# Unread matrix products beside TensorE's waits for its weights, and input statistics gathered half by half

**Profile.** How to read it: one execution, slowest core, us unless ns; L and a number is a source line. 1 busy time by engine, 2 the same in 40 slices (tenths; PEclk the granted TensorE clock), 3 DMA queues, 4 the chain that set the end, 5 groups by cost and what they waited for, 6 DMA issues and landing times.

```text
span 890.1 us, 6343 instructions; the slowest of 8 cores (886.1 to 890.1 us)
## 1 busy us (share of the span) xinstructions
PE 755.9 (85%) x1704; PEld 329.3 (37%) x1704; DVE 673.7 (76%) x959; ACT 542.8 (61%) x634; POOL 410.8 (46%) x194
## 2 busy tenths in 40 slices
PE   0006999989999999999979999989999999999920
PEld 0003444434444443444424444434444444444400
DVE  3673896744999999899974443533899999899995
ACT  0001223324999997899844333415899997799864
POOL 0000000004999997897700000004899997897700
PEclk9999999989999999999988888878999999999975
DMA  8992575205887885049999855616788875049999
GB/s 221 337 329 87 189 217 164 91 0 157 251 248 235 243 239 186 0 135 285 319 295 290 280 177 178 212 47 184 215 243 239 252 236 190 1 140 271 295 337 325
DMA packets 134387, 185.63 MB, mean 209 GB/s; under 512 B 5392, under 2 KB 101200, under 8 KB 134352
## 3 DMA queue, kind: packets, MB, share of 16 engines
q1 hardware_dynamic: 130448, 176.18, 64.9%
q10 hardware_dynamic: 3904, 9.06, 2.6%
HBM read 118.11 MB, written 67.11 MB: 208 GB/s over the span
## 4 chain that ended last, share of the span: by engine, by line
PE 77%; DVE 7%; DMA 5%; SPq 4%; issue 2%; ACT 2%; POOL 2%; DVEq 0%; ACTq 0%; POOLq 0%
PE ps_dw L633 25%; PE ps_conv L613 23%; PE ps_dw L575 19%; PE ps_conv L575 6%; SPq L441 4%; DMA body<-in_x 3%; DVE ps_dw L1081 2%; PE ps_dw L550 2%; DMA x_ring<-in_x 1%; ACT ps_conv L854 1%; POOL x_ring L510 1%; DVE ps_dw L1065 1%; PE ps_dw L613 1%; DVE body L1030 1%; DVE stat_ring L1231 1%
## 5 line engine op out<-in xcount | busy, mean ns | idle before, releaser
L633 PE MATMUL ps_dw<-body,diag 128*128 128x512 f32 x616 | 272.4, 594 | 1.0 <-DVE body L1075 1.0
L613 PE MATMUL ps_conv<-body,w_s 128*128 128x512 f32 x496 | 229.7, 616 | 0.0
L800 ACT ACTIVATE stat_ring<-body,taps 128x1024 f32<-128x1024 f32 x143 | 158.7, 1137 | 27.1 <-DVE body L1030 15.2
L510 POOL TENSOR_TENSOR fin_ring<-fin_ring,stat_ring 128x1024 f32<-128x1024 f32 x66 | 155.9, 2368 | 31.3 <-ACT stat_ring L800 26.3
L633 PEld LDWEIGHTS ps_dw<-body,diag 128*128 128x128 f32 x616 | 115.5, 189 | 147.2 <-issue 145.1
L1081 DVE SCALAR_TENSOR_TENSOR ps_dw<-body,taps,ps_dw 128x1024 f32<-128x1024 f32 x124 | 159.9, 1289 | 4.4
L613 PEld LDWEIGHTS ps_conv<-body,w_s 128*128 128x128 f32 x496 | 95.5, 195 | 127.2 <-issue 110.9
L1251 DVE BATCH_NORM_STATS2 h_stats<-body 128x6 f32<-128x512 f32 x112 | 70.4, 682 | 65.9 <-ACT body L874 65.8
L874 ACT ACTIVATE body<-ps_dw,bias 128x1024 f32<-128x1024 f32 x44 | 48.3, 1114 | 107.8 <-PE ps_dw L575 107.7
L1030 DVE SCALAR_TENSOR_TENSOR body<-ps_conv,neg_beta,x_ring 128x1024 f32<-128x1024 f32 x62 | 77.2, 1282 | 42.8 <-PE ps_conv L613 42.8
L733 ACT ACTIVATE unused<-body,neg_pivot 128x1024 bf16<-128x1024 f32 x64 | 72.6, 1134 | 31.2 <-DVE body L1030 31.2
(11 more groups left out here) (168 smaller groups left out, 728.9 us busy)
## 6 DMA issues: line engine op xcount, KB each, us to landing
x_ring<-in_x SPq DMA_DIRECT2D x40, 1024.0 KB, 8.5
x_dram<-body SPq DMA_DIRECT2D x64, 512.0 KB, 5.0
stat_ring<-in_x SPq DMA_DIRECT2D x24, 1024.0 KB, 6.9
out<-fin_ring SPq DMA_DIRECT2D x36, 512.0 KB, 8.0
fin_ring<-x_dram SPq DMA_DIRECT2D x33, 512.0 KB, 6.3
body<-in_x SPq DMA_DIRECT2D x15, 1024.0 KB, 26.1
body<-x_dram SPq DMA_DIRECT2D x29, 512.0 KB, 8.2
out<-fin_ring ACTq DMA_DIRECT2D x16, 512.0 KB, 5.7
```

The costliest lines, as they stand in the source:

```text
L510: nc.gpsimd.tensor_tensor(part, part, product, ALU.add).then_inc(tap_summed, 1)
L613: mm = pe.matmul(ps[:, n * BANK:(n + 1) * BANK], w2_s[:, i, o * P:(o + 1) * P], rows(i, k * ROWS + 1 + n * BROWS, BROWS), start=i == 0, st ...
L633: mm = pe.matmul(ps[:, n * BANK:(n + 1) * BANK], diag[:, o, m], rows(o, k * ROWS + 1 + dy + n * BROWS, BROWS, 1 + dx), start=m == 0, stop= ...
L800: nc.scalar.activation(grid(tap_part(o, k) if m == 0 else product_buffers[product_buffer[n]]), rows(o, k * ROWS + 1 + dy, ROWS, 1 + dx), A ...
```

**Starting point.**

- median of 3 runs: 917.76 us (896.75 to 923.26)
- the profiled execution, its own time: 892.04 us
- its span, slowest core: 890.1 us (cores 886.1 to 890.1)
- TensorE matmul busy: 755.9 us, 85%
- VectorE busy: 673.7 us, 76%
- ScalarE busy: 542.8 us, 61%
- mean granted TensorE clock of the cores: 0.934 to 0.936
- chain that ended last, TensorE's share: 77%

**Task.**

```python
def _L0_conv_ref(x, w1, b1, w2, b2):
    h = jax.nn.relu(conv1x1(instance_norm(x), w1, b1))
    return jax.nn.relu(conv1x1(instance_norm(h), w2, b2))

def _L1_conv_ref(x, attn_w1, attn_w2, refine_w, refine_b):
    p = jnp.mean(x, axis=(2, 3))
    a = jax.nn.sigmoid(jax.nn.leaky_relu(p @ attn_w1.T, SLOPE) @ attn_w2.T)
    y = depthwise_conv3x3(x * a[:, :, None, None], refine_w) + refine_b
    return jax.nn.leaky_relu(instance_norm(y), SLOPE)

# x is (16, 256, 128, 128) f32; _gn is a group norm of 32 groups
x = x + _L0_conv_ref(_gn(x), ...)
x = x + _L1_conv_ref(_gn(x), ...)
```

**Change tried.** Before the first image's two group means, TensorE waits for the raw weights and for the first half of the last input chunk, then makes three products of 128x128 by 128x512 out of the raw weights; one more stands between the means, and three behind the second. They write `ps_conv[:, 0, 0:512]`, which the first product of conv1 then starts anew. Ahead of conv2 of each image there are four more, after a wait that says that this PSUM area has been read. On VectorE, the input's early entry is now made of 13 chunks in place of 14, and for the first image its two halves are gathered behind the counts of chunk 13 and of chunk 14, where both stood ahead of the count of chunk 15.

```diff
+    X_EARLY = K - 3
...
+            def keep_busy(count):
...
+                for _n in range(count):
+                    pe.matmul(ps_conv[:, 0, 0:BANK], w1_raw[:, 0, 0:P],
+                              w1_raw[:].rearrange("p o c -> p (o c)"), start=True, stop=True)
+
             pe.wait_ge(const_pool, 6)
+            pe.wait_ge(first_weights_loaded, 16 * 2)
+            pe.wait_ge(first_x_loaded[K - 1], 16)
+            keep_busy(3)
             x_mean(0)
+            keep_busy(1)
             x_square(0)
+            keep_busy(3)
             for b in range(B):
                 conv1_phase(b)
+                if b == 0:
+                    pe.wait_ge(h_written, half(0, K - 2, 1))
+                else:
+                    pe.wait_ge(out_ready[1], b * K)
+                keep_busy(4)
                 conv2_phase(b)
...
             def gather(chain, steps, n, stats, last, more):
-                for o in range(HALVES):
-                    step(chain, steps, n, f"early{o}",
-                         lambda: V.bn_aggr(last[:, o, 1:3], stats[:, o].rearrange("p a b -> p (a b)")))
+                gather_half(chain, steps, n, stats, last, 0)
+                gather_half(chain, steps, n, stats, last, 1)
+                gather_sum(chain, steps, n, last, more)
...
             for k in range(K):
-                if k == K - 1:
-                    x_early(0)
                 count_x(0, k)
+                if k == X_EARLY:
+                    dve.wait_ge(x_counted, X_EARLY)
+                    gather_half(x_chain, X_STEPS, 0, x_stats, x_last, 0)
+                if k == X_EARLY + 1:
+                    gather_half(x_chain, X_STEPS, 0, x_stats, x_last, 1)
+                    gather_sum(x_chain, X_STEPS, 0, x_last, 0.0)
```

More of the change, by code:

```diff
@@ L87, in conv_preact_kernel @@
         u_part = sb("u_part", [P, HALVES, 2, K + 2])
-        x_stats = sb("x_stats", [P, HALVES, 2 * EARLY, 6])
-        x_last = sb("x_last", [P, HALVES, 3 + 12 * (K - EARLY)])
+        x_stats = sb("x_stats", [P, HALVES, 2 * X_EARLY, 6])
+        x_last = sb("x_last", [P, HALVES, 3 + 12 * (K - X_EARLY)])
         x_mv = sb("x_mv", [P, HALVES, 2])
@@ L934, in gather, with gather_half, gather_sum @@
             def gather(chain, steps, n, stats, last, more):
-                for o in range(HALVES):
-                    step(chain, steps, n, f"early{o}",
-                         lambda: V.bn_aggr(last[:, o, 1:3], stats[:, o].rearrange("p a b -> p (a b)")))
+                gather_half(chain, steps, n, stats, last, 0)
+                gather_half(chain, steps, n, stats, last, 1)
+                gather_sum(chain, steps, n, last, more)
+            def gather_half(chain, steps, n, stats, last, o):
+                step(chain, steps, n, f"early{o}",
+                     lambda: V.bn_aggr(last[:, o, 1:3], stats[:, o].rearrange("p a b -> p (a b)")))
+            def gather_sum(chain, steps, n, last, more):
                 step(chain, steps, n, "earlysum",
-                     lambda: V.tensor_scalar(last[:, :, 2], last[:, :, 2], float(EARLY * CP), more, ALU.mult, ALU.add))
+                     lambda: V.tensor_scalar(last[:, :, 2], last[:, :, 2], last[:, 0, 0:1], more, ALU.mult, ALU.add))
             def x_early(n):
-                dve.wait_ge(early_const, 2 * HALVES)
-                dve.wait_ge(x_counted, n * K + EARLY)
+                dve.wait_ge(x_counted, n * K + X_EARLY)
                 gather(x_chain, X_STEPS, n, x_stats, x_last, 0.0)
@@ L1037, in write_x1, with entry @@
                     write_x1_half(b, k, o)
-            def entry(stats, last, o, k, n):
-                if k < EARLY:
+            def entry(stats, last, early, o, k, n):
+                if k < early:
                     return stats[:, o, 2 * k + n, :]
-                at = 3 + 6 * (2 * (k - EARLY) + n)
+                at = 3 + 6 * (2 * (k - early) + n)
                 return last[:, o, at:at + 6]
@@ L1053, in count_x @@
                     for n in range(2):
-                        ins = V.bn_stats(entry(x_stats, x_last, o, k, n),
+                        ins = V.bn_stats(entry(x_stats, x_last, X_EARLY, o, k, n),
                                          first_x[:, o, k * CP + n * BANK:k * CP + (n + 1) * BANK] if b == 0 else
@@ L1241, in count_last_h @@
                             dve.wait_ge(h_written, half(b, K - 1, o))
-                        ins = V.bn_stats(entry(h_stats, h_last, o, K - 1, n),
+                        ins = V.bn_stats(entry(h_stats, h_last, EARLY, o, K - 1, n),
                                          rows(o, (K - 1) * ROWS + 1 + n * BROWS, BROWS))
@@ L1250, in count_h @@
                     for n in range(2):
-                        ins = V.bn_stats(entry(h_stats, h_last, o, k, n),
+                        ins = V.bn_stats(entry(h_stats, h_last, EARLY, o, k, n),
                                          rows(o, k * ROWS + 1 + n * BROWS, BROWS))
@@ L1270, in _ @@
             for o in range(HALVES):
-                for last in (x_last, h_last):
-                    V.memset(last[:, o, 0:1], float(EARLY * CP)).then_inc(early_const, 1)
+                for last, early in ((x_last, X_EARLY), (h_last, EARLY)):
+                    V.memset(last[:, o, 0:1], float(early * CP)).then_inc(early_const, 1)
+            dve.wait_ge(early_const, 2 * HALVES)
             for k in range(K):
-                if k == K - 1:
-                    x_early(0)
                 count_x(0, k)
+                if k == X_EARLY:
[4 more added lines that the diff above has]
+                    gather_sum(x_chain, X_STEPS, 0, x_last, 0.0)
             dve.wait_ge(x_counted, K)
```

**Estimate beforehand.** It took the kernel as bound by a chain of waits through three weight-waiting places and a nearly gapless TensorE. Gains of 1.2 + 0.8 + 3.0 + 1.5 = 6.5 us turn 917.76 into about 911 us, range 886 to 919.

**Outcome.** Change in run time: -0.69%.

The kernel with the change takes 889.27 us (median of 5 runs, 887.64 to 911.93). The kernel before, run beside it, takes 896.75 us (893.50 to 923.26, 5 runs). The ratio is 0.9931, with a 95% interval of 0.9911 to 0.9951: 0.7% faster, clear of the noise, within 2%. Two of the three runs behind the 917.76 us named at the outset (917.76 and 923.26) lie over 2% above the other three runs of before, which took 893.50 to 896.75 us; the ratio leaves such runs out.

The account below looks back on a forecast made before the run.

Parts of the forecast that it names:

- the earlier gathers: VectorE ahead of the last count: one of two gathers costing 1.84 us moves into idle time, giving about 0.8 us.
- Start of conv1: conv1's first chunk: unread products win back a 2.0 us cold start but can delay the chain; net gain 1.2 us.
- First conv2: Before the first conv2: four products fill idle time; first chunk 9.39 to about 7.1 us, shift 1.84 to about 1; 3.0 us.
- Second conv2: Before the second conv2: chunk 8.8 against 10.66 us, shift gives 0.8, products overrunning the idle time lose 1.2; net 1.5 us.
- That it reaches the end: Whole kernel: the chain of waits runs through three places and nearly gapless TensorE, so the 6.5 us won should reach the end.
- The way to the other side: First image's conv1: added activity starts the 0.81 throttle there, adding 27 us, about 935 us; slower by over 2%: 0.05.

**Why the prediction was right about the change and wrong about the time.**

**The cause.** The kernel is 0.7% faster (0.9931, interval 0.9911 to 0.9951) because TensorE no longer starts cold after three waits. "Mean core" stands here for the mean span of the cores whose mean granted clock was 0.925 to 0.945, over all executions of a kernel; the 883.0 us of the changed kernel come from its own five executions, the other means from a later set. With the unread products kept in number but narrowed from 512 columns to 2, the mean core took 889.1 us in place of 883.0 and all three cold starts came back: that is 6.1 of the 7.3 us by which the changed kernel's mean core is ahead of the 890.3 us of before. With the wide products and the statistics gathered as before it took 884.0, 6.3 us less than before. The rest is the earlier gathers, 1.0 us by these means with an error of 0.6, and 0.5 us by the traces, from the landing of the last input to conv1's first product.

**The time: this failed.** The prediction took 917.76 us, the median of the three runs at hand, as the base, subtracted 6.5 us and said 911; the change took 889.27. The failing step is the base. The profiled execution of before had taken 892.04 us and the lowest run 896.75; the two other runs, 917.76 and 923.26, were over 2% above that. With two more runs the median of before came out at 896.75, and over 26 later ones at 896.37. What lengthened those two runs was not recorded; in a later execution of 922.13 us two cores ran at a mean clock of 0.904 and 0.905, where 0.935 is usual. Taken from the profiled execution whose rows carried the sum, the forecast would have been 892.04 - 6.5 = 885.5 us; from the median of five runs it would have been 896.75 - 6.5 = 890.3. The measured 889.27 lies inside the stated 886 to 919, but toward its lower end, since the range was laid around the wrong base.

**The size of the change: right, its parts less so.** Forecast were 6.5 us, 0.7%; the ratio says 0.7%, the mean core 7.3 us with an error of about 0.5. The traces' parts add up to nearly the same, 2.2 + 0.5 + 3.1 + 1.5 = 7.3 us. The forecast's 1.2 for the start of conv1 was too small and its 0.8 for the gathers too large, and the two misses partly cancel.

**Start of conv1: the gain was taken too small.** The prediction gave conv1's first chunk 2.0 us, which it won (9.15 to 7.13 us as the mean of eight cores), and took off 0.8 for the chain that the unread products might delay. No delay came of it on balance. From the start of the last aggregation to conv1's first product the chain took 5.75 us in the mean of eight cores, against 5.90 before, so 2.2 us were won in all. A product in front holds the group mean back by some tenths, but the two records of that mean then take 0.28 us in place of 0.56. The earlier gathers, forecast at 0.8 us, gave 0.5 by the traces.

**First conv2: right.** 3.0 us were forecast; shift and first chunk went from 11.11 to 8.02 us, 3.1 us. The clock is what changed. With products 2 columns wide the granted clock is 0.50 in this place, as it was in the kernel before, core 2 (stretch, its length, busy time of PE, PEld, DVE, ACT, POOL, granted clock, DMA share, GB/s):

```profile
196.00:198.00 2.00, 2.00 (x4) 0.89 (x3) 0.00 (x0) 0.00 (x0) 0.00 (x0) 0.50 0.00 0
```

and with wide ones it is 1.00, core 6 of the changed kernel:

```profile
184.00:186.00 2.00, 1.65 (x8) 0.73 (x6) 1.09 (x5) 0.00 (x0) 0.69 (x1) 1.00 0.00 0
186.00:188.00 2.00, 2.00 (x9) 1.22 (x9) 0.77 (x5) 0.00 (x0) 0.00 (x0) 1.00 0.00 0
188.00:190.00 2.00, 2.00 (x6) 0.84 (x5) 0.00 (x0) 0.00 (x0) 0.00 (x0) 1.00 0.00 0
```

The Trainium skill, in "TensorE: Matmul & The Clock Gate" (Part 1, What's actually happening), says that the throttled state is the default and that activity releases it; the trace agrees, with 0.50 after the wait and 1.00 once products have streamed.

**Second conv2: the net right, by offsetting misses.** The prediction set a chunk shorter by 1.9 us and a shift shorter by 0.8 against 1.2 us lost because four products are longer than the wait (its own 4.4 less 3.10 is 1.3), 1.5 us net. The stretch from the end of conv1 to the end of the first chunk went from 15.13 to 13.67 us in the mean of eight cores, 1.5 us: 0.9 was lost and 2.4 won. The forecast had been read from one core on which the cold start was long; on that core alone the stretch fell by 1.8 us, and on two cores with a short one by 0.5. With only these four products left out the mean core took 884.5 us, 1.5 more with an error of 0.5, and that kernel's trace says 0.7. So this term lies between 0.7 and 1.5 us.

**That it reaches the end: right for most of it.** Between the images TensorE waits for conv1's input while the DMA engines are saturated (DMA share 0.9 to 1.1 there), which could have swallowed what the first image won. With four more products ahead of the first conv2, which held its shift back by 2.9 us, the mean core ended 3.0 us later, so a delay passes whole. A gain need not. In the two profiled executions the end of the first conv2's first chunk comes 6.4 us earlier (201.1 to 194.7 us, means of eight cores), the wait for input grows by 0.6 us, conv1 restarts 5.5 us earlier, and the last product ends 5.5 us earlier although the second conv2 adds its own gain. Over all executions the mean core shows 7.3 us, as much as the parts.

**The way to the other side: did not come.** The prediction feared that the added work would bring the clock of 0.81 into the first image too, for about 935 us (its own terms give 911 + 27 = 938). A granted clock of 0.81 does hold for conv1 of the second image, but not of the first; the later records of conv1's first chunks stay at 1.00 and 7.13 us.

**What to carry to other kernels.**

A wait of 3 to 4 us of TensorE for weights cost this kernel about 2 us more than itself, as the next products ran at half the clock, with another 0.8 us where a group of tiny products stood in between. Products that nobody reads won that back when they were wide and ended about when the weights came, and part of it even when they overran by 1 us; 2 columns wide they won nothing. Write them where PSUM is free and the next product starts anew, and judge them by the length of the first real chunk. Before a time is forecast, compare the profiled execution's own time with the median at hand: if they differ by 3%, look at the single runs behind the median before subtracting anything from it.

One cold start of the same kind is left in both kernels. Between the images TensorE waits for input for 5.5 to 8.9 us, and conv1 of the second image starts at half the clock on all eight cores, here on core 2 of the changed kernel, which restarts at 454.24 us:

```profile
456.00:459.00 3.00, 3.00 (x5) 1.34 (x4) 0.00 (x0) 0.00 (x0) 0.00 (x0) 0.50 1.09 291
459.00:462.00 3.00, 3.00 (x7) 1.24 (x7) 0.00 (x0) 1.12 (x1) 0.00 (x0) 0.88 0.91 247
```

What unread products would win there was not tried.

**What the runs showed of the hardware that was not expected.**

**A stretch at 0.81 that comes once and costs a core some 27 us.** In the kernel before, all cores' clocks fall to 0.81 at about 470 us and return at about 630; in the changed kernel this stretch begins at 461 to 465 and ends at 624 to 627, so it moved with the work and kept its length of about 160 us. It begins 7 to 13 us after the second image's conv1 has started again after its wait for input, on all eight cores within 2 us of each other in one kernel and 4 in the other. Conv1 of the first image, with the same products, stays at 1.00.

**Some cores escape it, in pairs.** The spans of the kernel with the wide products and the statistics gathered as before, by core:

```profile
core 0: 882.2 us, clock 0.940
core 1: 885.2 us, clock 0.937
core 2: 860.5 us, clock 0.970
core 3: 852.8 us, clock 0.974
core 4: 851.1 us, clock 0.972
core 5: 857.9 us, clock 0.972
core 6: 884.9 us, clock 0.937
core 7: 886.9 us, clock 0.940
```

and the same stretch in the windows of its core 1 and then of its core 2:

```profile
470.00:580.00 110.00, 110.00 (x211) 46.57 (x210) 53.74 (x72) 42.89 (x39) 0.00 (x0) 0.81 0.64 215
...
470.00:580.00 110.00, 106.04 (x249) 46.96 (x249) 58.39 (x88) 45.00 (x42) 0.70 (x1) 0.98 0.69 220
```

Cores 2 to 5 do the same work and end about 29 us earlier in the mean; the time is still set by the others. Over 26 executions of the kernel before, 50 cores lay at a mean clock of 0.96 to 0.97 with a mean span of 863.5 us, and 144 near 0.935 with 890.3. In every execution here the two cores of a pair (0 and 1, 2 and 3, 4 and 5, 6 and 7) share their level. Both levels are found in the executions of every kernel here, so it isn't an effect of the change. The Trainium skill, in "TensorE: Matmul & The Clock Gate" (Part 1, the note on the peak-current limiter), puts a clock of 13/16 on a whole die once three of its cores run dense products. The value agrees, 0.81. The reach does not: here cores 0 and 1 hold 0.81 while cores 2 and 3 of the same die are at 0.98, so the measurement decides. What picks the cores, and why the first image's conv1 is spared, was not tried.

**A cold start that the clock record doesn't show.** In the kernel whose unread products are 2 columns wide, core 2, whose conv1 starts at 72.77 us:

```profile
74.00:76.00 2.00, 2.00 (x3) 0.80 (x3) 0.00 (x0) 0.00 (x0) 0.00 (x0) 1.00 0.07 25
...
78.00:80.00 2.00, 2.00 (x6) 0.86 (x5) 0.00 (x0) 0.00 (x0) 0.00 (x0) 1.00 0.00 0
```

The granted clock reads 1.00 in both windows, yet 3 records end in the first and 6 in the second. Ahead of the first fall of the recorded clock, the count of products tells the speed here, and the recorded clock does not.
